# Routed tiles: the turn of the next tile's rows in the middle of a wide second layer

### What is the reference?

```python
xg = x_flat[token_ids]                       # rows sorted by expert
for e in range(NUM_EXPERTS):
    h = jax.nn.gelu(xg @ w1[e], approximate=False)     # 256 -> 1024
    y = jnp.where((bin_ids == e)[:, None], h @ w2[e], y)   # 1024 -> 256
out = jnp.zeros((T, hs), x.dtype).at[token_ids].add(w * y)
```

### What does the change do?

Where the second layer is that of a wide tile and there is a next tile, the turn is issued between the two halves of the second layer. Else it stays where it was. Of the 22 steps, 14 are changed: in 7 of them the turned tile is narrow (two transposes), in 7 it is wide (four). The steps of the other engines are unchanged.

```diff
-            def layer2(g):
+            def layer2(g, between=None):
                 j = g.n
                 m2h, m2l = m2[j == TILES - 1]
                 wait_from(pe, sem("y_ready"), j)
                 for h in range(halves(j)):
+                    if h == 1 and between is not None:
+                        between()
                     for m in range(KF):
                         if h == 0 and m % (KF // 2) == 0:
                             pe.wait_ge(sem("w2_split"), j * 2 + m // (KF // 2) + 1)
@@
             def tile_step(g):
                 layer1(g.n)
-                if has_next(g, 1):
-                    turn_tile(g.n + 1)
-                layer2(g.plus(-1))
+                if halves(g.n - 1) == HALVES and has_next(g, 1):
+                    layer2(g.plus(-1), between=lambda: turn_tile(g.n + 1))
+                else:
+                    if has_next(g, 1):
+                        turn_tile(g.n + 1)
+                    layer2(g.plus(-1))
```

### Where does the old version spend its time?

How to read it: one execution, slowest core, us unless ns; L and a number is a source line. 1 busy time by engine, 2 the same in 40 slices (tenths; PEclk the granted TensorE clock), 3 DMA queues, 4 the chain that set the end, 5 groups by cost and what they waited for, 6 DMA issues and landing times.

```text
span 1106.8 us, 27266 instructions
## 1 busy us (share of the span) xinstructions
PE 1073.8 (97%) x6943; PEld 952.0 (86%) x6943; DVE 876.4 (79%) x2588; ACT 556.7 (50%) x1573; POOL 620.3 (56%) x951
## 2 busy tenths in 40 slices
PE   7899998999999989999999999999999999999997
PEld 5667776888888879999999988888888888888886
DVE  4897778888888865887777776888888888888883
ACT  4666663443444367777787663343343433334332
POOL 3564332666666655677776753555555555555432
PEclk9999999999999999999999999999999999999997
DMA  6767764212221326767767721222222222222100
GB/s 179 229 201 225 228 204 136 61 63 73 74 77 57 108 76 216 236 222 236 249 222 249 231 91 44 64 67 73 69 71 69 69 81 63 64 83 62 50 22 22
DMA packets 134536, 136.04 MB, mean 123 GB/s; under 512 B 16492, under 2 KB 120392, under 8 KB 134472
## 3 DMA queue, kind: packets, MB, share of 16 engines
q1 hardware_dynamic: 125624, 126.06, 36.2%
q0 software_dynamic: 3072, 8.39, 2.2%
q10 hardware_dynamic: 5776, 0.83, 0.5%
HBM read 97.10 MB, written 38.14 MB: 122 GB/s over the span
## 4 chain that ended last, share of the span: by engine, by line
PE 73%; DVE 11%; POOL 6%; issue 5%; ACT 2%; DMA 2%; POOLq 0%; SPq 0%; DVEq 0%; ACTq 0%
PE bank L88 19%; PE bank L90 19%; PE bank L89 19%; PE bank L1792 8%; POOL rstd L361 3%; DVE msplit L1538 2%; PE bank L1807 2%; DVE stats L348 1%; PE bank L1737 1%; PE bank L1748 1%; DVE msplit L1545 1%; DMA wraw<-in_L_ffn_w_dram 1%; POOL veps L358 1%; DVE mxn L368 1%; DVE xn L368 1%
## 5 line engine op out<-in xcount | busy, mean ns | idle before, releaser
L88 PE MATMUL bank<-wsplit,xT_lo 128*128 128x512 f32 x512 | 207.9, 406 | 0.9 <-ACT my L1014 0.9
L89 PE MATMUL bank<-wsplit,xT_hi 128*128 128x512 f32 x512 | 202.4, 395 | 0.0
L90 PE MATMUL bank<-wsplit,xT_hi 128*128 128x512 f32 x512 | 202.3, 395 | 0.0
L1435 DVE SCALAR_TENSOR_TENSOR even<-bank,gw,even 128x256 f32<-128x256 f32 x320 | 153.1, 479 | 28.6 <-PE bank L90 26.1
L657 POOL TENSOR_TENSOR aT_lo<-aT,aT_hi 128x256 fp32r<-128x256 f32 x126 | 94.2, 747 | 137.1 <-ACT aT L921 136.1
L740 POOL TENSOR_TENSOR h_lo<-hf,h_hi 128x512 fp32r<-128x512 f32 (+1 forms) x92 | 140.6, 1552 | 20.9 <-ACT hf L1008 20.6
L916 ACT CAST aT_hi<-bank 128x256 fp32r<-128x256 f32 x190 | 71.2, 375 | 128.0 <-PE bank L1792 125.9
L90 PEld LDWEIGHTS bank<-wsplit,xT_hi 128*128 128x128 f32 x512 | 96.1, 188 | 23.0
L88 PE MATMUL bank<-gnn_hi,aT_lo 128*128 128x256 f32 x384 | 109.2, 284 | 0.9 <-DVE aT_lo L1376 0.9
L88 PE MATMUL bank<-mT,msplit 128*128 128x256 f32 (+1 forms) x368 | 103.7, 282 | 5.8 <-issue 3.5
L90 PE MATMUL bank<-gnn_hi,aT_hi 128*128 128x256 f32 x384 | 108.8, 283 | 0.0
(11 more groups left out here) (218 smaller groups left out, 3220.2 us busy)
## 6 DMA issues: line engine op xcount, KB each, us to landing
wraw<-in_L_ffn_w_dram SPq DMA_DIRECT2D x92, 512.0 KB, 4.7
kept<-st SPq DMA_DIRECT2D x64, 192.0 KB, 2.0
xa<-in_x_dram SPq DMA_DIRECT2D x64, 128.0 KB, 2.2
vin<-kept SPq DMA_DIRECT2D x64, 128.0 KB, 2.1
xin<-in_x_dram SPq DMA_DIRECT2D x64, 128.0 KB, 2.2
out_dram<-xo SPq DMA_DIRECT2D x64, 128.0 KB
routed_x<-zeros SPq DMA_DIRECT2D x22, 256.0 KB, 2.3
adjin<-in_adj_dram SPq DMA_DIRECT2D x64, 64.0 KB, 2.0
```

What stands on the lines that cost most here:

```text
L88: pe.matmul(out, lhs_lo, rhs_hi, start=first, stop=False)
L89: pe.matmul(out, lhs_hi, rhs_lo, start=False, stop=False)
L90: return pe.matmul(out, lhs_hi, rhs_hi, start=False, stop=last)
L1435: nc.vector.scalar_tensor_tensor(out=dst[:, :], in0=bank[EXPERT_BANK[c]][:, h * D:(h + 1) * D], scalar=gw[g.par][:, e:e + 1], in1=start[:, ...
```

### What were the times without the change?

| what | value |
|---|---|
| median of 3 runs | 1106.18 us (1105.97 to 1108.09) |
| the profiled execution, its own time | 1108.57 us |
| its span | 1106.8 us |
| granted clock, mean | 0.992 |
| PE busy over the span | 1073.8 us (97%) |
| DVE, ACT, POOL busy | 876.4 (79%), 556.7 (50%), 620.3 (56%) us |
| from 395 to 640 us: PE, DVE, ACT, POOL busy | 238.70, 185.24, 182.49, 173.48 of 245 us |
| waits of PE in that stretch, by the list of waits | 3.5 us once (issue), 2.3 us twice (DVE mT L1531) |
| costliest product of the tiles: L88 bank<-mT,msplit | 368 matmuls, 103.7 us, mean 282 ns |

### Faster or slower?

The edit cost 0.67% of the run time.

The changed kernel took 1114.18 us (median of 4 runs, 1112.16 to 1114.74), the kernel before, with its runs of both occasions, 1107.13 us (1105.97 to 1108.27). The ratio is 1.0067, 95% interval 1.0055 to 1.0079: slower by about 7 us, where 1107.2 us was forecast.

A forecast was written before the change was run, and what follows sets the result against it. TensorE was taken to bound the kernel where the change acts. 1106.2 us plus 1.3 for the narrow-tile steps and nothing for the wide gave 1107.5, lowered to 1107.2 for VectorE catching up; range 1105.4 to 1109.6 us.

The forecast's parts named there:

- TensorE bounds the stage, and nothing is removed: Where the change acts, TensorE is busy 19.91 of 20 us; only its idle time, some 0.1 us, can be won.
- Narrow turns: Second layer's thirteenth matmul, steps turning a narrow tile: TensorE waits 0.22 us longer for split weights, six steps, 1.3 us lost.
- Wide turns: Steps turning a wide tile: no added wait; turned rows ready near 498, second layer lasts until about 499.4, slack over 1 us.
- VectorE may catch up part of it: VectorE's weight splits: part of the loss recovered, 1107.5 to 1107.2 us; at best 2.24 us splits near 1.75, about 1105.2 us.
- TensorE's own cost of a turn in the middle: Transposes on TensorE, 0.22 us narrow, 0.46 wide, only move half a second layer later; no extra cost entered the sum.

### Why was the prediction wrong?

The kernel became 7 us slower (1107.13 to 1114.18 us), where about 1 us was expected; the profiled executions show the whole loss, 6.30 us, in the six triples of tiles (wide, wide, narrow) of the steady rhythm. The main cause: the late turn of a *wide* tile delays VectorE's row statistics, with them GpSimd's root and splits, and GpSimd's splits then hold up VectorE's two-input subtract in the next step, 1.93 us instead of 1.23, so that TensorE waits 0.64 us more for its turned rows in each triple of tiles. With the middle turn for wide tiles alone, the six triples took 4.99 us longer.

- **TensorE bounds the stage, and nothing is removed.** Right: its busy time is 1073.8 us before and 1075.0 after, at full clock in the steady rhythm.
- **Narrow turns: TensorE reaches the thirteenth matmul of the second layer, the first that needs the second half of its weights, 0.22 us earlier, and waits that much longer for them, 1.3 us in six steps.** Right in place and size: from start to start the step before that matmul grew from 0.37 to 0.60 us, by 0.23. With the change in these steps alone the six waits grew by 1.3 us together and the six triples by 1.52 us; the time, 1.0017 (0.9997 to 1.0037) of that before, agrees and doesn't prove it alone.
- **Wide turns: the turned rows come late, but with over 1 us to spare; nothing is due.** The first half is right: the turned rows were ready at 499.15 us and the next first layer started at 500.51, 1.36 us later, so TensorE doesn't wait for them there. (The pace of 0.13 us a matmul, read up to the start of a copy on ScalarE, is 0.12 us from start to start; nothing hangs on it.) "In the steps that turn a wide tile nothing of the kind is due" is the step that failed. It followed the late data to TensorE's next first layer and stopped there. It left out what stands behind them in VectorE's program, the statistics of the rows two tiles on. VectorE sat idle for 1.32 us before the turned rows and took up the statistics only behind them. These started 5.72 us ahead of the next turn where it had been 7.45, GpSimd came out of its root and its narrow piece without its 2.5 us of idle time, and the loss appeared one step further on, in a step that the change doesn't touch. With the whole change in place and only these statistics moved into VectorE's idle time, VectorE's first split of the next step took 1.23 us again, TensorE's waits for turned rows vanished, and the six triples took 1.29 us longer than before instead of 6.30; the time was 1.0028 (1.0014 to 1.0042) of that before.
- **VectorE may catch up part of it, as its splits may get out of GpSimd's way.** The contention was seen and its sign taken wrongly: 0.3 us were taken off the sum for it, and it made most of the loss. Busy time of VectorE rose by 13 us and of GpSimd by 11 over the same instructions. With GpSimd's split cut to 8 columns in both kernels (the high part used twice in the second layer), VectorE's splits of weights took 1.22 us in the mean, and the two kernels took 1104.8 and 1104.78 us. So the loss needs GpSimd's long pieces. In the narrow steps these act without any help of the change: the split of the second weights that TensorE waits for took 2.31 us in the kernel before too.
- **TensorE's own cost of a turn in the middle.** It was taken as zero, and is small: with the short GpSimd pieces the six triples took 194.08 us with the change and 193.92 without.

VectorE's split has two inputs in on-chip memory (SBUF), GpSimd's split and root have too. The traces show whoever starts second ending about one own duration after the end of the first: VectorE and GpSimd took 1.23 and 2.29 us when VectorE was first, and 1.93 and 1.31 us when GpSimd was. The Trainium skill, page "SBUF — State Buffer", section "Who interferes with whom", says that a VectorE instruction with two inputs from SBUF contends with a GpSimd instruction that reads SBUF, that the port pair they share is "an exclusive lock", and "Issue order, not op shape, decides who blocks." The durations just given agree. The Trainium skill says in the same section that a VectorE instruction with at most one SBUF input, outside the two-port modes, doesn't contend. The traces agree: the low part of the turned rows, which reads PSUM and SBUF, took 0.68 us in both kernels, each time while a GpSimd piece was under way.

What stays open: the medians differ by 7.05 us and the spans of the two profiled executions by 5.9 us; this difference lies within the spread of the runs. That GpSimd's pieces and VectorE's splits hold each other up is measured; which port or lock does it is not shown by a run here.

### What carries over to other kernels?

Before an operation is moved later on one engine, follow not only its own data but every operation that stands behind its consumers in their engines' programs, one or two steps on: here a slack of over 1 us was real and the loss came through the statistics behind it. Where VectorE and GpSimd both run operations with two inputs in SBUF, the order in which they start is part of the schedule: here VectorE's split started 0.11 us ahead of a GpSimd piece in one kernel and 0.46 us behind one in the other, and that decided which of them paid. A small idle time of an engine off the path (GpSimd's 2.5 us) may be what keeps the phases apart.

### What did the runs show of the hardware that was not expected?

VectorE's subtract of 128x1024 takes 1.22 us alone and up to 2.31 us beside GpSimd; GpSimd's subtract of 128x512 takes 1.29 us alone and up to 2.35; even its root on 128x1 grew from 0.57 to 1.44 us beside VectorE. VectorE's normalisation of 128x256 (L368) took 0.42 us in the mean with GpSimd's pieces cut to 8 columns and 0.85 us with whole pieces, both with the change, so it is held up as well. In the kernel before, this contention already cost some 2 us: with GpSimd's pieces cut to 8 columns the unchanged order took 1104.8 us against 1107.3, and the six triples 2.07 us less. Four transposes in the middle of a stream of 256-column matmuls cost TensorE about what they cost between two layers: 0.35 us from the first of them to the next matmul (497.21 to 497.56) against 0.38 before (492.81 to 493.19).
